# First batch of a macaron block: loads split over two queues, queries and latent keys projected ahead of the chosen tokens

### What is the reference?

```python
x = x + 0.5 * ffn(layernorm(x))        # r = sigmoid(xr @ W_r.T); k = relu(xk @ W_k.T)**2; r * (k @ W_v.T)
x = x + attn(layernorm(x))
x = x + 0.5 * ffn(layernorm(x))

def attn(x):
    nq  = rms(x @ w_cq, g_qnorm)       # 96 wide; q from it, 32 plain + 64 rotated features per head
    ckv = rms(x @ w_ckv, g_kvnorm)     # 32 wide; k1 (plain part) and v1 from it; k_rope from x, shared by the heads
    gate = softmax((x @ w_gate).mean(axis=1))
    idx = sort(top_k((x @ w_imp)[..., 0], 32))
    sel = x[idx]                       # ks, vs from the 32 chosen tokens
    kw, vw = x @ w_wink, x @ w_winv    # window branch
    out = g0 * causal(q, k1, v1) + g1 * full(q, ks, vs) + g2 * causal(q, kw, vw)
    return out @ w_proj
```

### Which lines change?

- Loads: before, SyncE issued all of them, and one semaphore covered the 13 that the first batch waits for. Now `x`, `ident` and the feed-forward weights stay on SyncE with semaphores of their own, `g_kv` stays there under the constants, and six other constants and the five late loads are issued by ScalarE.
- VectorE runs variance and normalisation of the first norm ahead of its waits for constants and for the late loads; the mask lands in another scratch buffer (`m_latn`).
- ScalarE runs one small exponential on a 128 x 1 tile before the first batch needs it.
- The three query projections and the plain latent key projection of group 0 stand right behind `tr_q` and `tr_k`, ahead of `codes` and `gather`. They read `m_nq` and `m_ck` and not the copies `nqb` and `ckb`.
- On VectorE the rotation products of the queries stand behind the last search step and ahead of `chosen`, the scan and the codes.
- The loads of `x` for batches 2 to 7 are issued behind the load of the second `wcs`, and VectorE waits for them 11 steps later.

```diff
@@ -80,9 +80,12 @@
 BATCH_UNITS = [u for s in sorted(MADE) for u in MADE[s]]
 
 
+FIRST_UNITS = BATCH_UNITS[:-2] + ["q_x1", "q_x2", "q_n", "k1_n"] + BATCH_UNITS[-2:] + ["kv"]
+
+
 def _sequence():
 
-    seq = [(u, 0) for u in BATCH_UNITS] + [(u, 0) for u in ("q_x1", "q_x2", "q_n", "k1_n", "kv")]
+    seq = [(u, 0) for u in FIRST_UNITS]
     for it in range(ITERS + 1):
         for n in range(NS):
             if it == 0 and n >= CUT or 0 < it < ITERS or it == ITERS and n < CUT or it == 0:
@@ -177,6 +180,7 @@
         gk_s = sb("gk_s", [KVL + ROPE, 1])
         power = sb("power", [128, 2 * NT])
         bank_free = sb("bank_free", [128, 1])
+        table = sb("table", [128, 1])
 
 
         stats, mv, var, rstd = (
@@ -243,7 +247,7 @@
                                           "xn2", "xt2", "latc", "row", "sq", "ss", "ms", "rs", "krm", "krope", "latn",
                                           "nq", "ck", "gmax", "gsub", "gexp", "ginv", "gates", "top", "rep", "cho",
                                           "rank", "code", "codel", "onehot", "selb")}
-        s_zero, s_gb = sem("s_zero"), sem("s_gb")
+        s_zero, s_gb, s_ident, s_ffn, s_scaled = (sem(n) for n in ("s_zero", "s_gb", "s_ident", "s_ffn", "s_scaled"))
         s_nqb, s_ckb, s_xtb, s_krope = (sem(n) for n in ("s_nqb", "s_ckb", "s_xtb", "s_krope"))
         s_wq, s_wl, s_wcs, s_wcw, s_wp = (sem(n) for n in ("s_wq", "s_wl", "s_wcs", "s_wcw", "s_wp"))
         s_unit = {n: sem(f"s_unit_{n}") for n in dict(SEQ)}
@@ -289,11 +293,13 @@
         x_view = x.rearrange("b (n p) c -> p b n c", p=128)
         out_view = out.rearrange("b (n p) c -> p b n c", p=128)
 
-        consts = [(ident, ident_c), (wr_s, wr_t), (wk_s, wk_t), (wv_s, wv_t), (gq_s, g_q), (wlat_s, w_lat),
-                  (wgate_s, w_gate), (wimp_s, w_imp), (coskr, coskr_c), (sinkr, sinkr_c)]
-        late = [(m_xk[:, 0:128], mask_c), (block_m[:], block_c), (iota[:], iota_c), (cosk[:], cosk_c),
-                (sink[:], sink_c)]
-        N_CONST = 16 * (len(consts) + 3)
+        ffn_weights = [(mu[:, 0:1], mu_r), (mu[:, 1:2], mu_k), (wr_s[:], wr_t), (wk_s[:], wk_t), (wv_s[:], wv_t)]
+        consts = [(wlat_s, w_lat), (gq_s, g_q), (wgate_s, w_gate), (wimp_s, w_imp), (coskr, coskr_c),
+                  (sinkr, sinkr_c)]
+        late = [(cosk[:], cosk_c), (sink[:], sink_c), (iota[:], iota_c), (block_m[:], block_c),
+                (m_latn[:, 0:128], mask_c)]
+        N_FFN = 16 * len(ffn_weights)
+        N_CONST = 16 * (len(consts) + 1)
         N_LATE = 16 * len(late)
         first_pair = ((0, 0), (1, 1))
         last_pair = ((0, B - 2), (1, B - 1))
@@ -325,14 +331,11 @@
                              x_view[:, b]).then_inc(done, 16)
 
             load_x(0, s_x0)
-            for dst, src in consts:
-                sp.dma_start(dst[:], src).then_inc(s_const, 16)
-            sp.dma_start(mu[:, 0:1], mu_r).then_inc(s_const, 16)
-            sp.dma_start(mu[:, 1:2], mu_k).then_inc(s_const, 16)
+            sp.dma_start(ident[:], ident_c).then_inc(s_ident, 16)
+            for dst, src in ffn_weights:
+                sp.dma_start(dst, src).then_inc(s_ffn, 16)
             sp.wait_ge(s_cvt, 1)
             sp.dma_start(gk_s[0:KVL, :], g_kv).then_inc(s_const, 16)
-            for dst, src in late:
-                sp.dma_start(dst, src).then_inc(s_late, 16)
 
             def load_wq(g):
                 sp.dma_start(wq_s[:], wq[g]).then_inc(s_wq, 16)
@@ -406,14 +409,14 @@
             load_nqb(0)
             load_ckb(0)
             krope(0)
-            for b in range(2, B):
-                load_x(b, s_xin)
             load_xtb(0)
             next_heads(0, 0, 0)
             load_wq(1)
             chosen_heads(0)
             sp.wait_ge(*unit_done(NOW0, "kv"))
             load_wcs(1)
+            for b in range(2, B):
+                load_x(b, s_xin)
 
             def mid(now):
                 new = now.made is not None and now.g == G - 1
@@ -643,9 +646,9 @@
                               start=True, stop=True)
                 ended(pe.matmul(o[:, 128:256], selb[:], wcs_s[:, 384:512], start=True, stop=True), "kv")
 
-            def query_features(now, name, d):
+            def query_features(now, name, d, src=nqb):
                 c = ("q_n", "q_x1", "q_x2").index(name) * 128
-                features(now, name, wq_s[:, c:c + 128], nqb[:], d)
+                features(now, name, wq_s[:, c:c + 128], src[:], d)
 
             def window_features(now, name):
                 c = ("kw_n", "kw_x1", "kw_x2").index(name) * 128
@@ -663,6 +666,8 @@
                 if n == 2:
                     window_features(now, "kw_n")
                 if n == 4:
+                    if now.first:
+                        pe.wait_ge(s_ckb, 16)
                     by_tiles(now, "v1", ckb, wl_s[:, 128:256])
                 if n == PV_OLD:
                     if not now.first:
@@ -677,6 +682,8 @@
                     turned(now, "s2", p2t)
                 if n == 9 and not now.last:
                     pe.wait_ge(s_wq, 16 * (it + 2))
+                    if now.first:
+                        pe.wait_ge(s_nqb, 16)
                     if now.g == G - 1:
                         pe.wait_ge(s_nqb, 16 * (now.made + 1))
                     query_features(now, "q_x1", 1)
@@ -719,18 +726,23 @@
                     if n >= T_LAG or not now.first:
                         transpose_step(now, n - T_LAG)
 
+            pe.wait_ge(s_ident, 16)
+            make(MADE0, "a_xt")
+            pe.wait_ge(s_ffn, N_FFN)
+            for name in BATCH_UNITS[1:5]:
+                make(MADE0, name)
             pe.wait_ge(s_const, N_CONST)
-            pe.wait_ge(s_cvt, 3)
-            for name in BATCH_UNITS:
+            for name in BATCH_UNITS[5:-2]:
                 make(MADE0, name)
             pe.wait_ge(s_wq, 16)
-            pe.wait_ge(s_nqb, 16)
-            query_features(NOW0, "q_x1", 0)
-            query_features(NOW0, "q_x2", 0)
-            query_features(NOW0, "q_n", 0)
+            pe.wait_ge(M["nq"], 1)
+            for name in ("q_x1", "q_x2", "q_n"):
+                query_features(NOW0, name, 0, m_nq)
             pe.wait_ge(s_wl, 16)
-            pe.wait_ge(s_ckb, 16)
-            features(NOW0, "k1_n", wl_s[:, 0:128], ckb[:])
+            pe.wait_ge(M["ck"], 1)
+            features(NOW0, "k1_n", wl_s[:, 0:128], m_ck[:])
+            for name in BATCH_UNITS[-2:]:
+                make(MADE0, name)
             chosen_projections(NOW0, 0)
             pe.wait_ge(s_masks, 2)
 
@@ -777,8 +789,7 @@
 
             with pe.Fori(0, B // 2) as i:
                 ffn(pair_of(i))
-            order = [u for u in emitted]
-            assert order[:len(BATCH_UNITS)] == SEQ[:len(BATCH_UNITS)]
+            assert emitted[:len(FIRST_UNITS)] == SEQ[:len(FIRST_UNITS)]
 
         @block.scalar
         def _(act):
@@ -884,12 +895,25 @@
                     extras(now, n)
                     exp_step(now, n)
 
+            for dst, src in consts:
+                act.dma_start(dst[:], src).then_inc(s_const, 16)
+            for dst, src in late:
+                act.dma_start(dst, src).then_inc(s_late, 16)
+
+            act.wait_ge(s_x2, 1)
+            act.activation(table[:], bank_free[:], ACT.Exp)
+            make(MADE0, 18)
+            act.wait_ge(s_cvt, 3)
+            for s in range(19, 58):
+                make(MADE0, s)
+            act.wait_ge(s_scaled, 1)
             act.wait_ge(s_const, N_CONST)
-            act.wait_ge(s_cvt, 3)
-            for s in range(NS * (G + 1)):
-                make(MADE0, s)
+            make(MADE0, 58)
+            make(MADE0, 59)
             take(NOW0, "q_n", q_out[:, 0:T], s_qn)
             take(NOW0, "k1_n", k_out[:], s_k1n)
+            for s in range(60, NS * (G + 1)):
+                make(MADE0, s)
 
             slots(NOW0, range(CUT))
             with act.Fori(0, B - 1) as b:
@@ -1329,26 +1353,31 @@
             dve.memset(bank_free[:], 0.0).then_inc(s_x2, 1)
             dve.wait_ge(s_x0, 16)
             make(MADE0, 12)
+            make(MADE0, 13)
+            make(MADE0, 16)
+            dve.wait_ge(s_ffn, N_FFN)
+            dve.tensor_scalar(om[:], mu[:], -1.0, 1.0, ALU.mult, ALU.add).then_inc(s_cvt, 1)
+            make(MADE0, 22)
+            make(MADE0, 23)
             dve.wait_ge(s_const, N_CONST)
-            dve.tensor_scalar(gqs_s[:], gq_s[:], SCALE, None, ALU.mult)
-            dve.tensor_scalar(om[:], mu[:], -1.0, 1.0, ALU.mult, ALU.add).then_inc(s_cvt, 1)
-            make(MADE0, 13)
+            dve.tensor_scalar(gqs_s[:], gq_s[:], SCALE, None, ALU.mult).then_inc(s_scaled, 1)
             dve.wait_ge(s_late, N_LATE)
             dve.tensor_copy(ident_b[:], ident[:]).then_inc(s_masks, 1)
-            dve.tensor_copy(mask_b[:], m_xk[:, 0:128]).then_inc(s_masks, 1)
+            dve.tensor_copy(mask_b[:], m_latn[:, 0:128]).then_inc(s_masks, 1)
             dve.wait_ge(s_masks, 2)
             dve.wait_ge(s_zero, 1)
```

(7 more changed lines are left out.)

### What did one profiled run look like?

How to read it: one execution, slowest core, us unless ns; L and a number is a source line. 1 busy time by engine, 2 the same in 40 slices (tenths; PEclk the granted TensorE clock), 3 DMA queues, 4 the chain that set the end, 5 groups by cost and what they waited for, 6 DMA issues and landing times.

```text
span 1672.6 us, 34435 instructions
## 1 busy us (share of the span) xinstructions
PE 1584.3 (95%) x10016; PEld 1035.9 (62%) x10016; DVE 1231.6 (74%) x3425; ACT 966.4 (58%) x2921; POOL 1328.0 (79%) x1255
## 2 busy tenths in 40 slices
PE   3699999999999999999999999999999999999966
PEld 2366666666666666666666666666666666666644
DVE  3487786778767786787777787778866887667658
ACT  1165665666556665656656666566556655566634
POOL 1198887898878898888878898888888888888841
PEclk9599999999999999999999999999999999999978
DMA  2322222221321222122222222221222123222101
GB/s 60 105 54 64 54 75 74 59 53 47 88 65 50 58 74 76 45 53 64 79 58 62 62 52 73 65 64 50 75 71 58 47 56 93 60 57 61 35 1 50
DMA packets 96993, 102.27 MB, mean 61 GB/s; under 512 B 37408, under 2 KB 55072, under 8 KB 96800
## 3 DMA queue, kind: packets, MB, share of 16 engines
q1 hardware_dynamic: 96800, 99.88, 22.8%
HBM read 27.95 MB, written 2.10 MB: 18 GB/s over the span
## 4 chain that ended last, share of the span: by engine, by line
PE 84%; DVE 9%; issue 4%; ACT 1%; SPq 1%; POOL 1%; DMA 0%; DVEq 0%; ACTq 0%; POOLq 0%
PE bank L588 31%; PE bank L609 15%; PE bank L510 10%; PE bank L620 9%; PE bank L506 6%; PE bank L593 2%; PE bank L500 2%; PE bank L631 2%; PE bank L700 2%; DVE negmax L1237 1%; PE bank L642 1%; PE bank L596 1%; PE bank L536 1%; DVE probs_t L1251 1%; PE bank L569 1%
## 5 line engine op out<-in xcount | busy, mean ns | idle before, releaser
L973 POOL TENSOR_SCALAR probs<-probs,linv 128x256 f32<-128x256 f32 (+3 forms) x1024 | 1115.0, 1102 | 226.3 <-DVE linv L1260 220.6
L797 ACT ACTIVATE probs<-bank,negmax 128x256 f32<-128x256 f32 (+3 forms) x1024 | 534.5, 527 | 521.8 <-DVE negmax L1237 410.4
L588 PE MATMUL bank<-heads 96*128 96x128 f32 (+3 forms) x2048 | 670.7, 439 | 7.2 <-issue 7.1
L1237 DVE TENSOR_REDUCE negmax<-bank 128x1 f32<-128x128 f32 (+2 forms) x768 | 367.3, 506 | 197.9 <-PE bank L596 104.5
L588 PEld LDWEIGHTS bank<-heads 96*128 96x128 f32 x2048 | 320.0, 191 | 166.5 <-issue 139.8
L609 PEld LDWEIGHTS bank<-ident,probs 128*128 128x128 f32 x2560 | 290.4, 141 | 164.9 <-issue 127.4
L609 PE MATMUL bank<-ident,probs 128*128 128x128 f32 x2560 | 387.0, 274 | 4.0 <-ACT probs_t L812 1.7
L797 ACT ACTIVATION_READ_ACCUMULATOR probs<-bank,negmax 128x1 f32 x1024 | 203.6, 199 | 0.0
L1251 DVE COPY probs_t<-bank 128x512 f32<-128x512 f32 (+2 forms) x384 | 179.8, 496 | 2.2 <-PE bank L609 2.2
L812 ACT ACTIVATE probs_t<-bank 128x128 f32<-128x128 f32 (+2 forms) x384 | 159.6, 454 | 13.7 <-issue 9.9
L1232 DVE TENSOR_REDUCE negmax<-bank 128x2 f32<-128x512 f32 x128 | 87.9, 687 | 49.6 <-PE bank L593 46.0
(11 more groups left out here) (201 smaller groups left out, 1856.2 us busy)
## 6 DMA issues: line engine op xcount, KB each, us to landing
heads<-heads SPq DMA_DIRECT2D x768, 64.0 KB, 2.0
wcs_s<-in_wc SPq DMA_DIRECT2D x32, 256.0 KB, 3.3
wcw_s<-in_wc SPq DMA_DIRECT2D x32, 256.0 KB, 3.1
heads<-k_out SPq DMA_DIRECT2D x128, 64.0 KB, 2.0
ksh<-s_out SPq DMA_DIRECT2D x384, 4.0 KB, 1.7
wq_s<-in_wq SPq DMA_DIRECT2D x32, 144.0 KB, 2.4
heads<-m_ck SPq DMA_DIRECT2D x32, 128.0 KB, 2.1
x_all<-in_x SPq DMA_DIRECT2D x8, 256.0 KB, 4.0
```

What stands on the lines that cost most here:

```text
L588: pe.matmul(o[:, at:at + w], qh[:, h * T + qt * 128:h * T + w], (k1h, kwh)[a][:, h * T:h * T + w], start=(at == 0), stop=False)
L797: m = act.activation(probs[:, p + at:p + at + w], s_bank[S_BANK[n]][:, at:at + w], ACT.Exp, bias=negmax[:, r:r + 1], accum_out=lsum[:, i:i ...
L973: m = pool.tensor_scalar(cols, cols, linv[:, i + j:i + j + 1], None, ALU.mult)
L1237: m = dve.tensor_reduce(negmax[:, r:r + 1], src[:, at:at + w], axis=AX.X, op=ALU.max, negate=True)
```

### How fast was the old version?

| | before |
|---|---|
| time, median of 3 (lowest to highest) | 1671.16 us (1670.16 to 1671.36) |
| profiled execution: its time, its span | 1674.2 us, 1672.6 us |
| busy in the span | TensorE 1584.3 us (95%), GpSimd 1328.0 (79%), VectorE 1231.6 (74%), ScalarE 966.4 (58%) |
| first score matmul starts at | 72.76 us |
| TensorE busy in 0:13, 13:20, 20:30, 30:40, 40:50 us | 0.00, 2.20, 4.74, 5.84, 1.94 us |
| TensorE busy in 50:60, 60:70, 70:80, 80:90 us | 8.59, 5.69, 7.24, 10.00 us |
| granted clock in 40:50, 50:60, 60:70, 70:80, 80:90 us | 0.59, 0.50, 0.50, 0.53, 1.00 |
| variance on VectorE; inverse root on GpSimd, first norm | 0.85 us; 1.02 us |
| 512-column projection of q or k at granted clock 0.50 | about 1.7 us |
| window copies, first round: two groups, start of first issue to end of last | 81.18 to 93.02 us |
| the add on GpSimd that the last eight of these copies wait for | ends at 87.65 us |
| first score on window keys (step 10) | 97.53 us |

### What did the forecast say?

TensorE is busy nearly throughout the rounds, so the dependent chain ahead of the first score sets the gain: 7.4 us at the front, first score 54.7 to 55.5 against 72.76, sum 17.5 us; 1653.3 us, 8 in 10 between 1649.5 and 1657.5.

### Faster or slower?

The edit saved 0.91% of the run time.

| | before | after |
|---|---|---|
| time, median of 4 | 1671.26 us (1670.16 to 1672.05) | 1656.03 us (1655.16 to 1659.59) |
| ratio | | 0.9909, 95% interval 0.9897 to 0.9922: 15.2 us less (13.0 to 17.2) |
| profiled execution: time, span | 1674.2, 1672.6 us | 1659.59, 1657.8 us |
| last search step ends | 47.51 us | 41.14 us |
| first score starts | 72.76 us | 57.38 us |

Both profiled executions are some 3 us longer than the median of their kernel (1674.2 against 1671.26, 1659.59 against 1656.03), so differences of the two spans are good to a few us only. The medians and ranges of the later side-by-side pair leave out one execution of the changed kernel (2824.96 us, mean clock 0.63) and one of the kernel before (1870.92 us, 0.84).

What follows compares the result with a forecast made beforehand.

Steps and rivals of the forecast that it cites:

- the chosen tokens: Ahead of the first score: they reach TensorE's projections of keys and window near 53 to 55 us, just fitting under the copies.
- the window copies: Behind the first score: x loads (3.4 us to issue) ahead of them lose nothing; the last eight wait for GpSimd's add anyway.
- a gain from the clock: TensorE no longer idles 7 us ahead of the score, so the granted clock may return sooner, worth up to 2 us.
- each microsecond at the first score comes off the end: Stretch ahead of the first score: a microsecond taken from its chain of dependent steps should come off the end.
- First term: Start of the kernel: first norm starts near 6.9 us, saving 6.1, and the 1.28 us table load goes; together 7.4 us.
- Second term: Last search step to first score: plain queries' take ends at 43.0 to 43.9 us, first score at 54.7 to 55.5.
- The rival of the forecast: Rounds after the earlier first score: clock stays 0.50 for some 40 us, costing about 20 us, giving 1674 us; slower: 0.02.

### Why was the prediction right, and where its steps were off?

**The cause of the gain.** The first batch has nothing to hide behind, and what ran ahead of the first score was a serial chain over all engines. The change shortened it: the first score starts at 57.38 us and not at 72.76, 15.4 us earlier, and the kernel became 15.2 us faster (13.0 to 17.2). The forecast was 1653.3 us, 8 times in 10 between 1649.5 and 1657.5; measured were 1656.03. The forecast had this cause right. Three of its steps failed: the size of the front, the chosen tokens and the window copies. All three made the kernel slower than forecast, and a gain from the clock that was larger than forecast made up for a part; that the total stayed in the range is in part luck.

**Both parts carry it.** The split loads, with the early norm and the early table load, gave 1665.05 us alone, 5.5 us less than before (4.0 to 7.2); no run separates these three. The order of the projections alone gave 1664.28, 6.7 less (4.3 to 9.0). Together 12.2 with half intervals of about 1.6 and 2.3 us, so the sum agrees with 15.2 (13.0 to 17.2), and no large interaction has to be assumed. In the traces of the two parts the first score came 8.35 and 10.1 us earlier, more than the medians fell. About 0.9 and 0.8 us of this belong to the execution (next paragraph), and the one trace of the kernel before is itself 3 us over its median; the rest of the difference stays open. So these runs do not confirm that each microsecond at the first score comes off the end.

**First term, the front: mechanism right, size 6.4 us and not 7.4.** The forecast let the first norm start at 6.9 us once it no longer waits for the loads in VectorE's order; it started at 7.75. The first load of `x` landed later: VectorE read it at 4.24 to 4.36 us in the six traces with the split loads, at 3.60 and 3.67 in the two without. That the second queue, which sends loads at the same time, causes it is likely, but no run isolates it. The table load of 1.28 us went as forecast.

In three of the traces the last search step ended 7.3 us earlier than before, in three 6.3 to 6.4. The 0.9 us between them depends on the execution. The last group of weight products of the first half step, eight matmuls, took 2.08 us in the changed kernel's trace and 1.16 in the first trace of the kernel whose x loads ScalarE issues:

```profile
17.58 2.08 PE L509 MATMUL bank<-wv_s,m_kr 128*128 128x128 f32 x8 [1.35 <-ACT m_kr L842]
```

```profile
17.57 1.16 PE L507 MATMUL bank<-wv_s,m_kr 128*128 128x128 f32 x8 [1.35 <-ACT m_kr L840]
```

In the trace of the kernel before it took 2.07, so 6.4 us compares like with like. With the order alone changed it took 1.16, and the search ended 0.8 us early with the old loads.

**Second term, the copies and the first score: right but for the shift of the front.** The take of the plain queries was put at 43.0 to 43.9 us and ended at 45.11. Of the 1.2 us above the upper bound 1.0 is the front (search done at 41.14, not 40.1); the projection took 1.9 us, where the slow end of its two prices was 1.7.

**The step that failed at the chosen tokens.** They were said to fit just under the copies. The forecast took VectorE's scan and product at the durations of the kernel before, 1.21 and 0.68 us. But the new order puts them where GpSimd adds the rotated queries, and they took 2.17 and 1.57. With GpSimd held idle until VectorE was done, they took 1.21 and 0.68 again and the adds 1.27 instead of 1.63 and 2.17, so the overlap is the cause. The Trainium skill, in "SBUF — State Buffer", section "Who interferes with whom", says that a VectorE instruction with two inputs in SBUF contends with a GpSimd instruction that reads SBUF; the traces agree for the scan, the product and the adds. The 1.85 us cost 0.7 us at the first score (16.2 us behind the search against 15.5 with the adds held back): in the changed kernel the chosen tokens come last, with the adds held back most likely the copies of the queries do. The median with the adds held back was 1655.44 us against 1656.03, no gain beyond noise.

**The step that failed behind the first score.** The x loads ahead of the window copies were said to cost nothing, since the last eight of these copies wait for GpSimd's add in any case. The add did keep its distance: in the kernel before it ended 7.6 us ahead of the first window score (87.65 and 95.25 us), in the changed kernel 7.6 us ahead of the time when TensorE was ready for that score (69.80 and 77.38). But there was hardly any room to lose. Where the score waited for the copies, it started 1.5 us behind the end of the last issue; in the kernel before that end was 93.02 us, so the room was about 0.7 us (an estimate from these rows). The six loads held SyncE until 70.57, past the add, and the first four copies, which were issued ahead of the add before, came behind it as well. All twelve were issued at 70.62 to 78.75 us, and TensorE waited 2.90 us at the first window score, 1.91 in a second trace of the same kernel.

With the loads issued by ScalarE at about 17 us, the wait was gone in both of its traces. In the side-by-side pair the first product of weights and values came 3.7 us earlier, and the kernel took 1652.56 us (1651.16 to 1653.53) beside 1656.84 of the changed one (1653.99 to 1662.72). The intervals of the two ratios to the kernel before still overlap, and in another run of that kernel the ratio was no better than the changed kernel's. The wait and its removal are shown; its price of 4 us is likely but not settled. The wait also needs SyncE to be late: with GpSimd's adds held back the chosen tokens came sooner, SyncE was through with the x loads at 67.66 us, ahead of the add, and TensorE did not wait, though the loads stood in the same place. There the first product of weights and values came at 89.22 us against 94.71, and the median still did not fall. The trace with the wait of 2.90 us is the slowest of its four executions (1659.59 us, the others 1655.16 to 1656.13), so the others may have waited less; they have no trace.

**The clock, on both sides.** Before, TensorE idled 7.07 us ahead of the first score, and the granted clock was 0.53 (near its lower level, 1.2 GHz) in 70:80. Now there is no such idle, and it was 1.00 (2.4 GHz) in 60:75. From the first score to the first product of weights and values the kernel before took 34.4 us, the kernel with the x loads on ScalarE, which has no wait, 31.4: 3.0 us, where the forecast said up to 2. The changed kernel took 37.3 and, in its second trace, 35.0: behind the wait the clock was 0.50 in 80:85, and 0.74 in the second trace. The Trainium skill, in "TensorE: Matmul & The Clock Gate", section "HAM oscillation — how this bites in real kernels", describes a matmul loop in which each wait for a DMA brings the clock down, and the next group of matmuls starts slow. The two traces of the changed kernel agree, with waits of 2.90 and 1.91 us; in the trace of the order alone the clock stayed at 1.00 behind a wait of 1.97 us, so it does not follow each time. The rival of the forecast, a clock that stays low for some 40 us, did not come about: 10 us behind the first score, and 10 us behind the wait, it was 1.00.

**How the total adds up.** The first score came at 57.38 us and not at 54.7 to 55.5: 1.0 us is the front and 0.7 the chosen tokens. Then the wait with its clock took back the gain of the earlier clock and more, in the traced executions. What stays open is how 15.4 us at the first score, 12.4 at the first product of weights and values and 14.8 at the end of the two traces go together. From the first to the last sum of a round (32 of them) the eight traces took 1473.9 to 1478.7 us, 1476.5 before and 1474.6 after; about 2 us of the difference between traces arises there, and no run isolates it.

### What carries over to other kernels?

Work that runs ahead of a pipeline with a full engine can be worth nearly its whole length (here 15.4 us at the first score, 15.2 in time): take from each wait in it all that does not need what is waited for, with semaphores of their own for the loads. When work is moved into idle time, look at what runs on the paired engine there (VectorE and GpSimd reading SBUF together), and at who issues the transfers behind it: moving loads "out of the way" on a busy issuing queue can put them ahead of copies that come due later. Before such a move is priced at nothing, work out how much room those copies have; here it was under 1 us. Look at the granted clock behind each idle stretch that is removed or added: in this case it rose sooner without the one, and fell behind two of three waits.

### What did the runs show of the hardware?

- Overlap slowed both engines, not one of them: the scan 1.21 to 2.17 us, the product 0.68 to 1.57, the adds on GpSimd 1.27 to 1.63 and 2.17. The ends of the four records follow each other as if the engines took turns: first add 45.58 us, scan 46.66, second add 47.72, product 48.26, each a little less than its lone duration behind the one before. This is read from the rows; no run tests it.
- With loads sent from a second queue as well, VectorE's first read of the first queue's first load came 0.6 to 0.8 us later, though that load was issued at the same time (0.73 and 0.74 us). No run isolates the second queue as the cause.
- The windows view gives a granted clock of 1.00 for 13:20 us of both kernels, yet eight matmuls of 128 columns took 2.05 us at 12.48 us and 2.08 at 17.58, against 1.11 us at 63.64 us. In this first stretch the durations are to be believed and not that column.
- In the traces that waited for the last of a row of copies the score started 1.5 us behind the end of its issue (78.75 to 80.28 us, 77.72 to 79.26, and 82.83 to 84.34 with the order alone changed).
